# Layer 1's dense matmuls in four row groups, six identity matmuls ahead of the first triples, the one-hot matrix in four pieces

### What is the reference?

```python
e = jnp.stack([tbl_f[ids[:, f]] for f in range(26)], axis=1)      # (512, 26, 32)
x1 = jnp.einsum('bik,bjk,hij->bhk', e, e, W1) + b1[None, :, None]  # H = 128
x2 = jnp.einsum('bik,bjk,hij->bhk', x1, e, W2) + b2[None, :, None]
z = jnp.sum(jnp.concatenate([x1, x2], axis=1), axis=-1)            # (512, 256)
h = jnp.concatenate([z, dense_ctx], axis=1)                        # (512, 272)
h = jnp.maximum(h @ W_top1 + b_top1, 0.0)                          # W_top1 (272, 512)
h = jnp.maximum(h @ W_top2 + b_top2, 0.0)                          # W_top2 (512, 256)
y = h @ W_top3                                                     # (512, 1)
```

### What was edited?

The dense input and its weights are loaded four times, each copy of 16 rows at partitions 0, 32, 64 and 96, by the sync engine behind its other loads (before: once each, by ScalarE at the start). The four dense matmuls of layer 1 each take one of these row groups and write to a bank of their own. TensorE does six identity matmuls ahead of the first triples. VectorE makes the distances and the one-hot matrix in four pieces of 384 columns each, with one tiny memset of its own behind each. TensorE's loop over the first three tiles is unrolled; ScalarE's is kept.

```diff
@@ -74,6 +74,7 @@
 W2_PIECES = [(SPLIT, FIELDS), (BASE, SPLIT), (0, BASE)]
 EARLY, MOST = 4, 9
 HALF = 7
+PIECES = 4
 LONGEST = 10
 
 
@@ -134,9 +135,9 @@
         vec_sb = sb("vec_sb", [P, VECS])
         bt1_sb, bt2_sb = vec_sb[:, BT1_AT:BT2_AT], vec_sb[:, BT2_AT:WT3_AT]
         wt3_sb, b1_sb, b2_sb = vec_sb[:, WT3_AT:B1_AT], vec_sb[:, B1_AT:B2_AT], vec_sb[:, B2_AT:VECS]
-        dense_sb = sb("dense_sb", [DENSE, BATCH])
+        dense_sb = sb("dense_sb", [P, BATCH])
         wt1_sb = sb("wt1_sb", [H, 2, TOP1])
-        wt1d_sb = sb("wt1d_sb", [DENSE, TOP1])
+        wt1d_sb = sb("wt1d_sb", [P, P])
         wt2_sb = sb("wt2_sb", [P, TOP1 // P, TOP2])
 
 
@@ -245,10 +246,12 @@
         z1_ps = h2_ps[:, TOP2:TOP2 + P]
 
 
-        h1_dve_ps, h2_dve_ps = tri_ps[:, 0, :], tri_ps[:, 1, :]
+        H1_BANKS = [2, 3]
+        h1_at = [h1_ps[:, 0:P], y_ps[:, P:2 * P]] + [tri_ps[:, bank, 0:P] for bank in H1_BANKS]
+        h2_dve_ps = tri_ps[:, 1, :]
 
         tower_ps = [z_ps, h1_ps, h2_ps, y_ps]
-        WARM_UP = 16
+        WARM_UP, BRIDGE = 16, 6
 
         def found_bank(b):
             return tri_ps[:, b, :] if b < BANKS else [y_ps, h2_ps][b - BANKS]
@@ -295,6 +298,10 @@
                              tables[f].rearrange("(p h) k -> p (h k)", h=STEPS)).then_inc(tables_in, 16)
             sp.dma_start(wt2_sb[:], wt2.rearrange("(c p) n -> p c n", p=P)).then_inc(top_in, 16)
             sp.dma_start(wt1_sb[:], wt1[0:2 * H, :].rearrange("(c p) n -> p c n", p=H)).then_inc(top_in, 16)
+            for m in range(TOP1 // P):
+                rows = slice(EMB * m, EMB * m + DENSE)
+                sp.dma_start(dense_sb[rows, :], dense).then_inc(dense_in, 16)
+                sp.dma_start(wt1d_sb[rows, :], wt1[2 * H:2 * H + DENSE, m * P:(m + 1) * P]).then_inc(dense_w_in, 16)
 
             def move(rows, k, to, values):
 
@@ -506,9 +513,15 @@
 
                 dve.wait_ge(counted, 2)
                 dve.wait_ge(late_ids_in, 16)
-                nc.vector.tensor_scalar(distance, late_idx, first_row[:, 0:1], None, ALU.bitwise_xor).then_inc(distance_made, 1)
-                dve.wait_ge(distance_made, 1)
-                nc.vector.tensor_scalar(one_hot, distance, STEPS, None, ALU.is_lt).then_inc(one_hot_made, 1)
+                pieces = [slice(at, at + looked * P // PIECES) for at in range(0, looked * P, looked * P // PIECES)]
+                for piece in pieces:
+                    nc.vector.tensor_scalar(distance[:, piece], late_idx[:, piece], first_row[:, 0:1], None,
+                                            ALU.bitwise_xor).then_inc(distance_made, 1)
+                    let_pool_read()
+                for i, piece in enumerate(pieces):
+                    dve.wait_ge(distance_made, i + 1)
+                    nc.vector.tensor_scalar(one_hot[:, piece], distance[:, piece], STEPS, None, ALU.is_lt).then_inc(one_hot_made, 1)
+                    let_pool_read()
 
             def look_up(units):
 
@@ -611,7 +624,7 @@
             dve.wait_ge(h1_ready, TILES)
             dve.wait_ge(vecs_in, 16)
             for m in range(TOP1 // P // 2, TOP1 // P):
-                nc.vector.tensor_scalar(h1_sb[:, m, :], h1_dve_ps[:, m * P:(m + 1) * P], bt1_sb[:, m:m + 1], 0.0,
+                nc.vector.tensor_scalar(h1_sb[:, m, :], h1_at[m], bt1_sb[:, m:m + 1], 0.0,
                                         ALU.add, ALU.max).then_inc(h1_used_dve, 1)
             dve.wait_ge(h2_ready, TILES)
             for m in range(TOP2 // P // 2, TOP2 // P):
@@ -621,10 +634,10 @@
 
         @block.tensor
         def _(pe):
-            def keep_warm(matmuls):
+            def keep_warm(matmuls, bank):
 
                 for _ in range(matmuls):
-                    nc.tensor.matmul(y_ps[:, 0:P], ident[:], ident[:], start=True, stop=True)
+                    nc.tensor.matmul(bank[:, 0:P], ident[:], ident[:], start=True, stop=True)
 
             def transpose_w1(bank, parts):
                 for i, weights in enumerate(parts):
@@ -634,7 +647,7 @@
 
 
             pe.wait_ge(ident_made, 2)
-            keep_warm(WARM_UP)
+            keep_warm(WARM_UP, y_ps)
 
             pe.wait_ge(w1s_made, 1)
             pe.wait_ge(biases_made, 1)
@@ -673,7 +686,7 @@
                 transpose_group(tower_ps[g], HIGH, a, b).then_inc(early_ps, 1)
 
             pe.wait_ge(fold_used, FIELDS)
-            pe.wait_ge(one_hot_made, 1)
+            pe.wait_ge(one_hot_made, PIECES)
             pe.wait_ge(tables_in, 16 * in_tables)
             for i, (_, f) in enumerate(LOOKED_UP):
                 if i == 2 * (BANKS + 1):
@@ -704,7 +717,7 @@
                 pe.wait_ge(pairs_ready, n * 2 + (t + 1))
                 if t == LOW:
                     pe.wait_ge(diag_ready, n + 1)
-                    if type(n) is int:
+                    if n == 0:
 
                         pe.wait_ge(found_made, FOUND_BANKS)
 
@@ -713,7 +726,7 @@
                 for r in runs:
                     run = t * RUNS + r
 
-                    if not (type(n) is int and run < BANKS):
+                    if n or run >= BANKS:
                         pe.wait_ge(tri_used, n * (2 * RUNS) + (run - BANKS + 1))
                     for q in range(PER_BANK):
                         s = r * PER_BANK + q
@@ -745,25 +758,19 @@
 
             def layer1(n):
 
-                shared = type(n) is int
-
-                dense_n = dense_sb[:, n * P:(n + 1) * P] if shared else dense_sb[:, bass.ds(n * P, P)]
-                for part in range(3):
-                    if part:
-
-                        pe.wait_ge(z_used, n * 2 + part)
+                for m in range(TOP1 // P):
+                    rows = slice(EMB * m, EMB * m + DENSE)
+                    nc.tensor.matmul(h1_at[m], wt1d_sb[rows, :], dense_sb[rows, n * P:(n + 1) * P], start=True, stop=False)
+                for part in range(1, 3):
+
+                    pe.wait_ge(z_used, n * 2 + part)
                     for m in range(TOP1 // P):
-                        cols = slice(m * P, (m + 1) * P)
-                        weight, x = [(wt1d_sb[:, cols], dense_n), (wt1_sb[:, 1, cols], z_sb[:, 1, :]),
-                                     (wt1_sb[:, 0, cols], z_sb[:, 0, :])][part]
-                        bank = h1_dve_ps if shared and m >= TOP1 // P // 2 else h1_ps
-                        first = m in ((0, TOP1 // P // 2) if shared else (0,))
-                        last = nc.tensor.matmul(bank[:, cols], weight, x, start=(part == 0 and first),
-                                                stop=(part == 2), skip_group_check=True)
+                        last = nc.tensor.matmul(h1_at[m], wt1_sb[:, 2 - part, m * P:(m + 1) * P], z_sb[:, 2 - part, :],
+                                                start=False, stop=(part == 2))
                 last.then_inc(h1_ready, 1)
 
             def layer2(n):
-                shared = type(n) is int
+                shared = n == TILES - 1
 
 
                 order = [0, 2, 1, 3] if shared else list(range(TOP1 // P))
@@ -782,12 +789,13 @@
             def layer3(n):
                 pe.wait_ge(h2_used, n + 1)
                 for c in range(TOP2 // P):
-                    if type(n) is int and c == TOP2 // P // 2:
+                    if n == TILES - 1 and c == TOP2 // P // 2:
                         pe.wait_ge(h2_used_dve, 1)
                     last = nc.tensor.matmul(y_ps[0:1, 0:P], wt3_sb[:, c:c + 1], h2_sb[:, c, :],
                                             start=(c == 0), stop=(c == TOP2 // P - 1))
                 last.then_inc(y_ready, 1)
 
+            keep_warm(BRIDGE, tri_ps[:, BANKS - 1, :])
             make_triples(0, LOW)
             make_triples(0, HIGH)
 
@@ -799,11 +807,11 @@
 
             pe.wait_ge(vecs_in, 16)
             pe.wait_ge(top_in, 32)
-            pe.wait_ge(dense_in, 16)
-            pe.wait_ge(dense_w_in, 16)
-
-
-            with pe.Fori(0, TILES - 1) as n:
+            pe.wait_ge(dense_in, 16 * (TOP1 // P))
+            pe.wait_ge(dense_w_in, 16 * (TOP1 // P))
+
+
+            for n in range(TILES - 1):
                 make_z(n)
                 layer1(n)
                 make_triples(n + 1, LOW, range(0, 2))
@@ -819,8 +827,6 @@
 
         @block.scalar
         def _(act):
-            act.dma_start(dense_sb[:], dense).then_inc(dense_in, 16)
-            act.dma_start(wt1d_sb[:], wt1[2 * H:2 * H + DENSE, :]).then_inc(dense_w_in, 16)
 
             act.wait_ge(zero_made, 1)
             nc.scalar.copy(diag[:].rearrange("p s g l -> p (s g l)"),
@@ -877,7 +883,7 @@
 
                 act.wait_ge(h1_ready, n + 1)
                 for m in chunks:
-                    nc.scalar.activation(h1_sb[:, m, :], h1_ps[:, m * P:(m + 1) * P], ACT.Relu,
+                    nc.scalar.activation(h1_sb[:, m, :], h1_at[m], ACT.Relu,
                                          bias=bt1_sb[:, m:m + 1]).then_inc(h1_used, 1)
 
             def hidden2(n, chunks=range(TOP2 // P)):
```

### Where does the old version spend its time?

The page is one execution under the profiler, slowest core; times in us unless marked ns, Lnnn a source line. Parts: engine busy times, 40 slices in busy tenths (PEclk is TensorE's granted clock), DMA queues, the critical chain, the costliest instruction groups (busy, mean ns, idle before and its releaser), DMA issues.

```text
span 159.8 us, 3831 instructions
## 1 busy us (share of the span) xinstructions
PE 150.2 (94%) x1287; PEld 145.8 (91%) x1287; DVE 105.1 (66%) x676; ACT 75.0 (47%) x222; POOL 92.6 (58%) x101
## 2 busy tenths in 40 slices
PE   6989999953999999999999999999999999999984
PEld 6979999833999999999999999999999999999982
DVE  2631995999999999899999669609936950000010
ACT  5569998787656810144671014456201445720111
POOL 5777777777777777777777777777874000000000
PEclk9999999999689999999999999999999999999999
DMA  4983852000001120011011110001111000001000
GB/s 86 349 178 136 249 153 57 12 14 14 16 12 28 16 46 14 13 16 14 12 30 35 24 14 15 14 12 26 26 30 12 0 0 0 13 10 22 4 0 1
DMA packets 7154, 6.90 MB, mean 43 GB/s; under 512 B 2322, under 2 KB 6214, under 8 KB 7140
## 3 DMA queue, kind: packets, MB, share of 16 engines
q1 hardware_dynamic: 4100, 5.16, 11.3%
q0 software_dynamic: 2976, 1.52, 6.7%
q10 hardware_dynamic: 64, 0.07, 0.2%
HBM read 6.01 MB, written 0.00 MB: 38 GB/s over the span
## 4 chain that ended last, share of the span: by engine, by line
PE 73%; POOL 9%; issue 7%; DVE 5%; DMA 5%; ACT 1%; DVEq 0%
PE tri_ps L720 32%; PE z_ps L735 25%; POOL emb L338 9%; PE h_ps L761 7%; PE h_ps L777 4%; DMA emb<-in_tbl,idx 3%; DVE fold_t L483 2%; PE h_ps L742 2%; DMA idx<-in_ids 1%; PE y_ps L787 1%; PE tri_ps L761 1%; DVE emb_t L426 1%; DVE pairs L396 1%; DVE diag L279 1%; PE tri_ps L777 1%
## 5 line engine op out<-in xcount | busy, mean ns | idle before, releaser
L338 POOL DMA_INDIRECT emb<-in_tbl,idx x92 | 91.0, 989 | 28.4 <-issue 27.7
L720 PE MATMUL tri_ps<-diag,pairs 128*112 128x108 f32 (+1 forms) x512 | 52.6, 265 | 2.2 <-ACT diag L279 2.2
L720 PEld LDWEIGHTS tri_ps<-diag,pairs 128*112 128x112 f32 (+1 forms) x512 | 51.5, 180 | 3.1 <-issue 3.1
L735 PE MATMUL z_ps<-triples,fold 106*128 106x128 f32 (+1 forms) x352 | 40.0, 275 | 0.0
L735 PEld LDWEIGHTS z_ps<-triples,fold 106*128 106x128 f32 (+1 forms) x352 | 39.6, 192 | 0.0
L864 ACT COPY triples<-tri_ps 112x352 f32<-112x352 f32 (+1 forms) x64 | 31.1, 486 | 18.0 <-PE tri_ps L720 17.7
L396 DVE TENSOR_TENSOR pairs<-emb_t 128x192 f32<-128x192 f32 (+11 forms) x136 | 38.2, 348 | 0.2
L871 ACT ACTIVATE z_sb<-z_ps,b2x 128x128 f32<-128x128 f32 x4 | 1.5, 367 | 37.1 <-PE z_ps L735 37.1
L657 PE MATMUL tri_ps<-w_line,w_sb 128*128 128x184 f32 (+1 forms) x104 | 17.0, 315 | 0.0
L279 DVE COPY diag<-emb_t 32x256 f32<-32x256 f32 (+3 forms) x54 | 16.1, 298 | 0.9
L614 DVE TENSOR_SCALAR h_sb<-tri_ps,vec_sb 128x128 f32<-128x128 f32 x2 | 0.6, 345 | 24.2 <-PE tri_ps L761 24.2
(11 more groups left out here) (93 smaller groups left out, 131.0 us busy)
## 6 DMA issues: line engine op xcount, KB each, us to landing
emb<-in_tbl,idx POOLq DMA_INDIRECT x92, 2.4
wt_sb<-in_W_top SPq DMA_DIRECT2D x2, 512.0 KB, 8.7
w_sb<-in_L_rec_W SPq DMA_DIRECT2D x1, 768.0 KB, 6.5
triples<-in_late_ids SPq DMA_DIRECT2D x1, 750.0 KB
w_sb<-in_L_rec_W SPq DMA_DIRECT2D x1, 576.0 KB, 13.8
triples<-in_tbl SPq DMA_DIRECT2D x4, 125.0 KB
w_sb<-in_L_rec_W SPq DMA_DIRECT2D x1, 338.0 KB, 4.3
w_sb<-in_L_rec_W SPq DMA_DIRECT2D x1, 320.0 KB, 14.4
```

Source lines behind the costliest of these rows:

```text
L338: nc.gpsimd.indirect_dma_start(out=emb[:, t, col:col + EMB], out_offset=None, in_=tables[f], in_offset=bass.IndirectOffsetOnAxis(ap=idx[:, ...
L720: last = nc.tensor.matmul(tri_ps[0:ROWS[t], run % BANKS, q * width:(q + 1) * width], pairs[:, s, START[t]:START[t + 1]], diag[:, s, :, :]. ...
L735: last = nc.tensor.matmul(z_ps[:, 0:P], fold[0:ROWS[t], t, l, :], triples[0:ROWS[t], t, l, :], start=(t == LOW and l == FROM[t]), stop=(t ...
```

### What were the times without the change?

| what | value |
|---|---|
| time, median of 3 runs | 161.41 us (161.28 to 162.45) |
| the profiled execution, its own time | 161.62 us |
| its span | 159.8 us |
| TensorE matmul busy | 150.2 us, 94% |
| VectorE busy | 105.1 us, 66% |
| ScalarE busy | 75.0 us, 47% |
| GpSimd busy | 92.6 us, 58% |
| mean granted TensorE clock | 0.989 |

### What was expected?

TensorE, all but never idle from the first triples, was taken as the bound as long as its inputs keep up; 1.8 us at tile 3's start plus 0.6 behind it gave 2.4 us, so 159.0 us, range 157.7 to 160.6.

### Did it help?

The kernel now needs 1.1% less time.

The changed kernel takes 159.69 us (median of 4 runs, 158.93 to 160.28), the kernel before 161.39 us in the same comparison: a ratio of 0.989, 95% interval 0.986 to 0.993, 1.7 us faster. The profiled execution took 160.28 us, the longest of the four, with a span of 158.4 us, against 161.62 and 159.8 us before, so its trace shows 1.4 us of gain.

What follows compares the result with a forecast made beforehand.

Steps and rivals of the forecast that it cites:

- Dense matmuls, 0.6 us a tile: Layer 1's eight dense passes take 1.15 us in each tile; four row groups side by side save 0.6 us a tile.
- Six identity matmuls fill the gap ahead of tile 0's triples and keep the clock, up to 1.6 us: Ahead of tile 0's triples: no clock fall to 0.50, so 128 passes take 12.5 us, not 14.1; up to 1.6 us.
- Gathers beside the one-hot matrix, 0.7 us: On GpSimd, two gathers take 1.52 and 1.39 us against 0.94; pieces return about 0.7 of 1.0 us, moving every later gather.
- Tile 3's triples can start 1.8 us earlier: TensorE would want 4.1 us earlier at tile 3's triples; slack of 1.1 plus 0.7 from gathers allows only 1.8 us.
- Tile 3's dense matmuls, 0.6 us: Behind the start of tile 3's triples only that tile's dense matmuls still count, saving 0.6 us.
- The moved loads and the unrolled loop, nothing: The moved loads of dense input and weights and TensorE's unrolled loop were counted as nothing.

### Why was the prediction right, and where a step of it missed?

The prediction was 159.0 us with a range of 157.7 to 160.6; the kernel takes 159.69 us, 1.7 us less than before (ratio 0.989, 0.986 to 0.993), where 2.4 were forecast.

The main cause of the outcome: TensorE may start a tile's triples only when VectorE's last diagonal copy for that tile is done, and that copy waits for GpSimd's gathers, which follow each other at about 1.25 us (0.94 us each and 0.30 us to the next). In the traces the change takes 2.6 us of dense matmuls and 1.6 us of slow clock in tile 0 from TensorE and lets it start 1.0 us earlier, 5.2 us in all. TensorE came to tile 1 with 3.3 us of this and could start its triples only 1.1 us earlier than before (68.08 us against 69.18), after a wait of 2.0 us; the slow clock behind that wait cost 1.7 us more. With the dense matmuls of tiles 1 and 2 that left 0.71 us at the start of tile 3's triples (125.15 against 125.86), where TensorE had no wait, and 0.65 us of dense matmuls lie behind it, of a span 1.4 us shorter.

That the gathers set this is shown: with four gathers of tile 1 left out of the changed kernel, and TensorE's work the same, TensorE waited at the start of no later tile and the ratio fell from 0.989 to 0.978 (0.972 to 0.984), by about 1.8 us. That the wait at tile 1 brings the slow clock is less sure: with six identity matmuls put into the wait the clock stayed at 1.00 there, but each of the two kernels has one trace.

Point by point:

- **Dense matmuls, 0.6 us a tile.** Right. From the first dense pass to the first z pass it is 0.43 us instead of 1.08. The Trainium skill, "TensorE: Matmul & The Clock Gate", section "Measured speedup vs the span model", has a speedup of 3.07 for four row groups at 512 columns. This trace agrees in kind, with 1.08 / 0.43 = 2.5 at 128 columns of float32 in two passes. The row groups with the moved loads and the unrolled loop, and nothing else, gave 0.8 us (0.995, 0.992 to 0.998), not 4 x 0.65 = 2.6: in the trace TensorE waited 0.70 us at tile 2 and 0.25 us at tile 3, which accounts for part of the difference.
- **Six identity matmuls fill the gap ahead of tile 0's triples and keep the clock, up to 1.6 us.** Right for the place in the changed kernel's trace, wrong for the kernel. Tile 0's triples took 12.49 instead of 14.11 us. TensorE then came 3.3 us early to tile 1, waited 2.0 us for VectorE's copy, and behind this wait the granted clock fell (0.61 and 0.54 in the two windows that follow, the lower of its two levels being 0.50, 1.2 GHz). The first triples of tile 1 took 2.97 instead of 1.73 us and layer 2 took 2.45 instead of 1.97: 1.7 us, all that had been won in tile 0. The prediction had turned the surplus into waits, but put what a wait does to the clock at nothing. It also looked at one gap only: TensorE waits 1.95 us for the folded weights (up to 36.46 us in the trace before) and then 2.17 us ahead of the triples, and the six matmuls stand in the second. With four gathers left out the clock fell behind the first of these waits, ahead of the six matmuls (0.50 from 36 to 38 us). With the six identity matmuls as the only change seven of ten executions had a mean clock of 1.0, against six of 25 before, and the kernel took 0.998 of the time (0.995 to 1.002); without them the changed kernel took 0.990 (0.983 to 0.996), as with them. So they bring nothing that can be measured. With six more put into the wait at tile 1 the clock stayed at 1.00 there and the span of the profiled execution was 157.1 us; by the time, 0.986 (0.979 to 0.993), that gain is not established.
- **Gathers beside the one-hot matrix, 0.7 us.** Right. The two gathers and the one behind them took 3.96 us (1.52 + 1.39 + 1.05) and now take 2.95, 1.0 us less. How many gathers the long operations meet changes from trace to trace: in two others with the matrix in one piece, with the identity matmuls alone and with the row groups alone, the three took 3.53 us (1.58 + 0.94 + 1.01) and 3.54, which is 0.6 us above 2.95. With the pieces as the only change, 0.7 us came (0.996, 0.993 to 0.999). The Trainium skill, "GPSIMD Engine Reference", section "Specifications", says that GpSimd's SBUF interfaces are shared with VectorE and that it contends with VectorE's instructions in a 2-port mode or with two SBUF inputs. The trace agrees on the contention, 1.52 us for a gather beside a VectorE operation of 1.02 us for the one-hot matrix, against 0.94 in the open; which mode that operation ran in no run here shows.
- **Tile 3's triples can start 1.8 us earlier: 1.1 us of slack behind VectorE's last copy, and 0.7 us by which the gathers move.** This step failed: it was 0.71 us. The sum took every later gather to bring its data 0.7 us earlier. The last gather of tile 3's fields 22 to 24 was indeed issued 0.67 us earlier (119.21 against 119.88), but VectorE could read its data no earlier (122.32 against 122.29): 3.1 us from issue to use instead of 2.4. VectorE's last copy for tile 3 ended at 124.7 us in both traces, which left 1.1 us, and TensorE, late from the slow clock in tile 1, used only 0.71 of it. What set the longer time from issue to use stays open.
- **Tile 3's dense matmuls, 0.6 us.** Right, 0.65.
- **The moved loads and the unrolled loop, nothing.** Not quite for the loads: in the five traces with the loads moved the first gather starts at 3.05 to 3.19 us, in the three with the loads at their old place at 3.35 to 3.47, so the stream of gathers begins 0.2 to 0.4 us earlier. What this gives by itself no run shows, nor what the unrolled loop gives.

The size that was off is thus the lead at tile 3: 0.71 us in the trace instead of 1.8, which makes 1.4 us instead of 2.4; by the medians it is 1.7. Two of the four executions took 158.93 and 159.15 us (spans 157.1 and 157.3), at the predicted 159.0; the other two, the profiled one among them, 160.2 and 160.3. The mean clock was 1.0 in the first of these and 0.989 in the other three, so the slow clock alone doesn't separate them, and only the profiled one has a trace: what the shorter two did at tile 1 is open.

The identity matmuls alone, the row groups with the moved loads and the unrolled loop alone, and the pieces alone gave 0.3, 0.8 and 0.7 us. Their sum of 1.8 us, each term known to about 0.5 us, is near what the whole change gave. The difference from the 1.6 us of slow clock and the 2.6 us of dense matmuls shows already where each stands alone.

### What carries over to other kernels?

Where an engine with hardly any idle time is fed tile by tile from another stream, measure the slack at each tile's start before adding up what is taken from that engine: here it was 0.6 to 1.1 us, and 5.2 us of shorter or earlier work became 1.4. A wait that is created this way can also cost more than its own length, when the granted clock falls behind it, as in the changed kernel's trace (2.0 us of wait, 1.7 us of slow clock). What lies behind the last start counts in full (0.65 us here). What shortens the feeding stream counts as far as it reaches that start: of 1.0 us saved at two early gathers and the one behind them 0.67 us was left when the gather for tile 3 was issued, and nothing of it when its data was used in the changed kernel's trace, though with the pieces alone 0.7 us came through to the time.

### What was not expected of the hardware?

- The granted clock is not the same in each execution of one program. A wait of 1.90 us ahead of tile 0's triples was followed by no fall in one kernel (with the pieces alone); in the kernel before one of 2.17 us was. Over 25 runs of the kernel before, the six with a mean clock of 1.0 averaged 160.93 us and the eleven near 0.98 averaged 161.87. With the row groups alone it made hardly any difference: 160.61 us in the four runs at 1.0, 160.76 in the six near 0.99. Why the clock falls in one execution and not in the next stays open.
- The time from the issue of a gather to the moment VectorE could use it ranged from 2.2 to 3.7 us for the same fields in kernels whose gathers are the same. For the last gather of tile 3's fields 22 to 24 it was 2.2 us with six more identity matmuls at tile 1 (118.86 to 121.09) and 3.7 without any (118.93 to 122.62). Nothing in the traces was found that sets it; it moves a tile's start by as much as the whole slack.
- Passes in four row groups start within 10 ns of each other (63.60 to 63.61 us), but the second passes only 0.2 us later (63.81 to 63.83).
